# A four-layer graph and attention network on one core: layer 0's sources, keys and values beside the edge scatter, its queries beside the edge pass, additions two chunks back

**Profile.** The page is one execution under the profiler, slowest core; times in us unless marked ns, Lnnn a source line. Parts: engine busy times, 40 slices in busy tenths (PEclk is TensorE's granted clock), DMA queues, the critical chain, the costliest instruction groups (busy, mean ns, idle before and its releaser), DMA issues. The chain is left out here.

```text
span 8118.5 us, 71770 instructions
## 1 busy us (share of the span) xinstructions
PE 5715.8 (70%) x20790; PEld 3397.1 (42%) x20790; DVE 4422.6 (54%) x10830; ACT 1060.9 (13%) x2591; POOL 4144.5 (51%) x4069
## 2 busy tenths in 40 slices
PE   4866657746667668847676677395778888874886
PEld 3544333325544333336533344163443224333775
DVE  7575457773255545552255777776652884546111
ACT  1211101111110010011120122121001001001221
POOL 1776627733457737705362566205762774772232
PEclk9998556658988865669855899697889998665998
DMA  1100323325533423316432233203342774332554
GB/s 49 45 23 18 86 84 106 106 50 156 156 93 105 100 62 105 105 43 172 122 64 64 77 92 87 60 8 102 101 101 91 210 210 110 105 105 72 165 163 127
DMA packets 355848, 791.05 MB, mean 97 GB/s; under 512 B 96685, under 2 KB 212666, under 8 KB 341298
## 3 DMA queue, kind: packets, MB, share of 16 engines
q0 software_dynamic: 213504, 491.66, 24.4%
q1 hardware_dynamic: 141963, 294.80, 10.7%
HBM read 708.94 MB, written 77.24 MB: 97 GB/s over the span
## 5 line engine op out<-in xcount | busy, mean ns | idle before, releaser
L2095 PE MATMUL bank<-arena 128*125 128x256 f32 (+3 forms) x5824 | 2640.8, 554 | 919.6 <-DMA arena<-TAB,arena 422.5
L2078 POOL DMA_INDIRECT arena<-TAB,arena x2080 | 1988.3, 956 | 1393.8 <-DMA TAB<-arena 759.1
L2095 PEld LDWEIGHTS bank<-arena 128*125 128x125 f32 x5824 | 1123.0, 235 | 2389.8 <-DVE arena L2118 730.8
L2138 DVE TENSOR_TENSOR arena<-bank,arena 125x256 f32 (+3 forms) x2912 | 1359.9, 467 | 1345.3 <-PE bank L2095 1112.5
L2078 POOL DMA_INDIRECT arena<-TABa,arena x832 | 820.5, 986 | 647.5 <-DVEq L138 300.3
L2118 DVE TENSOR_SCALAR arena<-arena 128x125 f32<-128x125 f32 x2080 | 675.9, 325 | 35.1 <-DMA TAB<-arena 35.0
L1306 POOL DMA_INDIRECT SUM<-arena x192 | 307.9, 1604 | 622.4 <-DVE arena L1527 587.2
L1715 POOL DMA_INDIRECT REC<-arena x400 | 473.2, 1183 | 290.4 <-DVE arena L1933 168.9
L1357 PE MATMUL bank<-arena 128*128 128x256 f32 x2048 | 486.6, 394 | 131.4 <-DVE arena L1515 69.1
L1524 DVE TENSOR_TENSOR arena<-bank,arena 128x512 f32<-128x512 f32 x96 | 66.5, 693 | 926.8 <-PE bank L1371 926.8
L297 PE MATMUL bank<-arena 128*125 128x256 f32 (+4 forms) x1600 | 452.1, 430 | 134.8 <-issue 40.8
(11 more groups left out here) (493 smaller groups left out, 5777.5 us busy)
## 6 DMA issues: line engine op xcount, KB each, us to landing
arena<-L_ffn_pack SPq DMA_DIRECT2D x32, 2054.0 KB, 8.1
arena<-L_ffn_pack SPq DMA_DIRECT2D x64, 1026.0 KB, 5.4
arena<-TAB,arena POOLq DMA_INDIRECT x2080
arena<-DLR SPq DMA_DIRECT2D x52, 500.0 KB
arena<-SLR SPq DMA_DIRECT2D x31, 500.0 KB
arena<-TABa,arena POOLq DMA_INDIRECT x832
TAB<-arena SPq DMA_DIRECT2D x20, 625.0 KB
arena<-L_ffn_b SPq DMA_DIRECT2D x96, 128.0 KB, 5.5
```

What stands on the lines that cost most here:

```text
L2078: e.indirect_dma_start(out=m.G[k % RING][:, 0:m.width], out_offset=None, in_=m.table[:, :], in_offset=bass.IndirectOffsetOnAxis(ap=eidx[:, ...
L2095: e.matmul(ps[0:P, 0:m.full], m.S[k % SRING], m.G[k % RING], start=True, stop=True).then_inc(*put("pass_p", m.g, "summed", k))
L2138: e.tensor_tensor(o, banks.of(m.g, "added", k)[0:P, 0:m.full], o, ALU.add).then_inc(*put("pass_v", m.g, "added", k))
```

**Timings so far.**

| | us |
|---|---|
| median of 3 runs | 8123.23 (8112.95 to 8127.08) |
| the profiled execution | 8120.22 |
| its span | 8118.5 |
| busy: PE, DVE, POOL, ACT | 5715.8, 4422.6, 4144.5, 1060.9 |
| share of PE, DVE, POOL, ACT | 70%, 54%, 51%, 13% |

**Reference program.**

```python
xn = _layernorm(x)
x = x + _L0_gnn_ref(xn, ...) + _L0_mix_ref(xn[None], ...)[0]

def _L0_gnn_ref(x, edge_index, W, att_src, att_dst, bias, gamma, beta):
    h = (x @ W).reshape(n, H, C)
    a_src, a_dst = einsum(h, att_src), einsum(h, att_dst)
    alpha = leaky_relu(a_src[src] + a_dst[dst])        # loops are added to the edges
    alpha = exp(alpha - segment_max(alpha, dst)[dst])
    out = segment_sum(h[src] * alpha / (segment_sum(alpha, dst)[dst] + 1e-16), dst) + bias
    return layer_norm(out) * gamma + beta

def _L0_mix_ref(x, w_qkv, b_qkv, ...):
    q, k, v = split(x @ w_qkv + b_qkv)                 # 8 heads of 32
    k, v = _ln(k, kln_g, kln_b), _ln(v, vln_g, vln_b)  # per head
    out = q @ (k.T @ v / 3125)
    h = gelu((out + x) @ w1 + b1)
    return h @ w2 + b2 + x
```

**Patch.**

1. **Order in layer 0.** `l0_begin_dve` (the two additions on X) comes before fence 2. After it come `source_*`, `spread_*` (the first part of `logits_*`, now a function of its own) and `l0_keys_*`, all while GpSimd scatters; fence 3 is gone. `source_sp` no longer waits for TERMa: TABa and TERMa are counted apart, the gathers wait for TERMa, and DVE in `logits_dve` and the pass wait for TABa.
2. **Keys and values.** The heads' means are taken out of the weights and the bias once, so that a unit has no mean to subtract; keys and values are kept for ten tiles, and PE adds up a pair of units (`kvsum`) as soon as it is done, between the tiles of the next.
3. **Queries and the rest** of the mixing are steps beside layer 0's edge pass, on banks 4 to 7; the pass has banks 0 to 3.
4. **`add` two chunks back** in passes with heads (layers 0 and 2).
5. **`adx` lies as [6H, KC]** instead of [KC, 6H] in both layers: the casts write 416 contiguous values, the lookup reads with a step of 416 values.

```diff
@@ main sequence of DVE (the other engines alike)
         norm_dve(e, "n0")
+        l0_begin_dve(e)
         fence(e, 2)
-        l0_mix_dve(e)
-        fence(e, 3)
         source_dve(e, gats[0])
+        spread_dve(e, gats[0])
+        l0_keys_dve(e)
         r = rest(e, r + 1)
...
-        pass_dve(e, gats[0].run)
+        pass_dve(e, gats[0].run, [l0_queries_dve(e)])
...
@@ keys and values
+    def l0_keys_pe(e):
...
+        for u in range(len(UNITS) + 2):
+            if u < len(UNITS):
+                t0, k = UNITS[u]
+                lin_n_pe(e, g + "kv"[k], XT, 2, m0W[k], D, range(t0, t0 + 5), sem="mix_p", lo=0, hi=6)
+            if u > 2 and u % 2 == 1:
+                e.wait_ge(*of(g, "headed", u - 2))
+                for t in range(5 * (u // 2 - 1), 5 * (u // 2)):
+                    for k in range(2):
+                        ins = e.matmul(pair[k][0][:, 0:128], m0k[:, t % 10, k * 128:(k + 1) * 128],
+                                       m0v[:, t % 10, k * 128:(k + 1) * 128], start=(t == 0), stop=(t == T - 1))
+                ins.then_inc(*put("mix_p", g, "kvsum", u // 2 - 1))
...
+    def l0_keys_dve(e):
...
+                settle(e, e.tensor_reduce(s, v, AX, ALU.add), "mix_v")
+                settle(e, e.tensor_scalar(s, s, 1.0 / 32, None, ALU.mult), "mix_v")
+                settle(e, e.tensor_tensor(v, v, bcast(s, 32, 2), ALU.subtract), "mix_v", g, "weights", i)
...
@@ queries: PE at chunk c_0(ci) = 8 + 54 * ci and on
+            for oo in range(2):
+                yield c_0(ci) + 2 * oo
...
+            for k in range(2):
+                yield c_0(ci) + 8 + 2 * k
...
+            for oo in range(2):
+                yield c_0(ci) + 18 + 4 * oo
...
+            for j in range(w // P):
+                yield c_0(ci) + 30 + 4 * j
...
@@ pass_dve
-        for k in range(KC + 1):
+        lag = 2 if m.heads else 1
+        for k in range(KC + lag):
             upto(k)
             onehot(k + 2)
             if m.heads and k < KC:
                 weigh(k)
-            if k:
-                add(k - 1)
+            if k >= lag:
+                add(k - lag)
@@ source_sp
-        e.dma_start(rows(a.terms, P), a.asT).then_inc(*land("gat_t", a.g, "terms"))
-        e.wait_ge(*of(a.g, "terms"))
+        e.dma_start(rows(a.terms, P), a.asT).then_inc(*land("gat_u", a.g, "terms"))
@@ spread_dve (spread_act alike), logits_pe, logits_dve
-                e.tensor_copy(a.adx[:, :, n // 3, n % 3], banks.of(a.g, "adx", n)[0:P, 0:KC]).then_inc(
+                e.tensor_copy(a.adx[:, n, :], banks.of(a.g, "adx", n)[0:P, 0:KC]).then_inc(
...
-                                   a.adx[:, i * 16 + k].rearrange("p j s -> p (j s)"), start=True, stop=True)
+                                   a.adx[:, :, i * 16 + k], start=True, stop=True)
...
         hots(0)
+        e.wait_ge(*of(a.g, "table"))
```

More of the change, by code:

```diff
@@ L326, in unit_of @@
[L326 to L439, removed]
-            for k in range(2):
-                ins = e.matmul(pair[k][:, 0:128], kN[:, t, k * 128:(k + 1) * 128], vN[:, t, k * 128:(k + 1) * 128],
-                               start=(t == 0), stop=(t == T - 1))
-        ins.then_inc(*put("mix_p", g, "kvsum"))
@@ new lines, in l0_keys_sp @@
+    def l0_keys_sp(e):
+        e.dma_start(m0b2, vec_n("L0_mix_b2")).then_inc(*land("mix_b", "m0", "last"))
+        for i, name in enumerate(("wk0", "wv0")):
+            e.dma_start(m0W[i], mat(inp[name])).then_inc(*land("mix_w"))
+        for v, name in zip(m0b, ("bk0", "bv0")):
+            e.dma_start(v, vec_n(name)).then_inc(*land("mix_w"))
+        for v, name in zip(m0prm, ("kln_g", "kln_b", "vln_g", "vln_b")):
+            e.dma_start(v, vec_n("L0_mix_" + name)).then_inc(*land("mix_w", "m0", "loads"))
@@ new lines, in l0_queries_sp @@
+    def l0_queries_sp(e):
+        e.wait_ge(*of("n0", "turn", len(CH) - 1, 1))
+        e.wait_ge(*of("m0", "biased"))
+        e.dma_start(m0wq, mat(inp["wq0"])).then_inc(*land("mix_q"))
+        e.dma_start(m0w1, mat(inp["L0_mix_w1"])).then_inc(*land("mix_q"))
+        e.dma_start(m0w2, mat(inp["L0_mix_w2"])).then_inc(*land("mix_q"))
+        vec_t(e, m0bq, inp["bq0"]).then_inc(*land("mix_q"))
+        vec_t(e, m0b1, inp["L0_mix_b1"]).then_inc(*land("mix_q", "m0", "more"))
+    def l0_keys_pe(e):
+        g = "m0"
+        e.wait_ge(*of(g, "weights", 1))
+        pair = [banks.take(g, "kvs", k, **PAIR) for k in range(2)]
+        for ps, before in pair:
+            if before:
+                e.wait_ge(*of(*before))
+        for u in range(len(UNITS) + 2):
[9 more added lines that the diff above has]
+                ins.then_inc(*put("mix_p", g, "kvsum", u // 2 - 1))
@@ new lines, in l0_keys_act @@
+    def l0_keys_act(e):
+        g = "m0"
+        for u in range(len(UNITS) + 1):
+            if u < len(UNITS):
+                v, vv, tt, tv, s2, s3, gg, bb = unit0(u)
+                e.wait_ge(*of(g, "centred", u))
+                if u > 1:
+                    e.wait_ge(*of(g, "summed", u - 2))
+                e.activation(tt, v, ACT.Square).then_inc(*put("mix_s", g, "squared", u))
+            if u > 0:
+                s2, s3 = unit0(u - 1)[4:6]
+                e.wait_ge(*of(g, "spread", u - 1))
+                e.activation(s3, s2, ACT.Sqrt).then_inc(*put("mix_s", g, "std", u - 1))
@@ L3077, in sync_program @@
         fence(e, 1)
-        l0_mix_sp(e)
+        l0_keys_sp(e)
+        l0_queries_sp(e)
         fence(e, 2)
-        fence(e, 3)
         source_sp(e, gats[0])
```

301 lines of the change are left out of this document (157 added, 144 removed).

**After the run.** Change in run time: -1.5%.

| | us |
|---|---|
| before, median of 4 runs | 8125.15 (8112.95 to 8129.58) |
| changed, median of 4 runs | 8001.28 (7998.23 to 8006.92) |
| ratio | 0.9853 (0.9837 to 0.9868) |
| forecast | 7979 (7945 to 8050) |

The account below looks back on a forecast made before the run. It saw layer 0's ordering held by work independent of the scatter, layer 2's start by strided casts, passes by DVE's waits for PE and POOL's pace. Terms -59 - 17 + 3 - 41 - 30 = -144 gave 7979 us, range 7945 to 8050.

Parts of the forecast that it names:

- (3): Layer 0's edge pass: additions two back free some 28 us, queries beside it add DVE and PE work; +3 us.
- (6): The lookup's second factor, read with a step of 832 bytes instead of contiguously, costs nothing: 0 us.
- (1): Layer 0's ordering starts at 767.4 instead of 826.5, as source, casts and keys run beside the scatters: -59 us.
- row of 7.08 us: Layer 0's scatters: one takes 7.08 us instead of 0.97 while DVE adds 125x6400 from SBUF to SBUF.
- + 2.2 + 0.3: Layer 0, behind POOL's scatters: landing 2.2 us and issue 0.3 until the ordering starts at 767.4.
- Rival B: Layer 0: keys end last, at 779 instead of 744, and the pass grows by 30 us; 8020 us, chance 0.13.
- (2): Layer 0's logits: DVE's one-hots start when piece 0 is there, so piece 2 goes out earlier; -17 us.
- rival D: Layer 0's pass becomes bound by PE at a low clock: 718 instead of 547, +171; 8147 us, chance 0.03.
- (4): Layer 2's start: SyncE rests 13.3 us earlier and contiguous casts at PE's pace save 28; together -41 us.
- rival A: Lookups of layers 0 and 2: the strided read costs 4.7 ns per element, +80; 8060 us, chance 0.15.
- (5): Layer 2's pass: additions two back take 0.57 us off each wait above its floor; -30 us.
- Rival C: Layer 2's pass: additions two back bring nothing, as PE's backlog ends last; 8009 us, chance 0.09.

Follow-up runs that it names:

- experiment 5: Changed kernel with a plain semaphore instruction instead of GpSimd's drain at the rest behind the scatters: 8002.2 us.
- experiment 6: Changed kernel with layer 0's queries and what follows them run ahead of the pass, not beside it: 8067.3 us.
- experiment 9: Kernel before with one edit alone, additions two chunks back in the passes of layers 0 and 2: 8097.6 us, ratio 0.9962.
- experiment 1: Changed kernel with additions one chunk back again in layers 0 and 2: 8042.5 us.
- experiment 10: Kernel before, unedited, run once more for a second profile of layer 2's pass: 8114.5 us in one run.
- experiment 4: Changed kernel with each addition in the passes of layers 0 and 2 waiting only for the addition before it: 7953.6 us, ratio 0.9783.

**Why the prediction was right, and where its sum was off.**

The sign held, and so did the mechanisms of the large terms: the new order, the casts and layer 2's pass. Those of two small terms did not: the 28 us of layer 0's pass in (3) and the free lookup in (6). The time lies within the range and 4 us inside the forecast's own, 7945 to 8005. The sum was -144; the pair of profiles has -113 and the medians -124, and the misses of 9 us and more all lie on the dear side. Term by term:

(1) **Start of the ordering**, -59 forecast, -50.1 measured. The gain in POOL's own end, 6 us, holds in size: the last scatter started at 761.4 to 764.9 in nine of the ten other profiles of this order and at 766.7 in one (769.5 to 769.9 in three of the old); the profiled execution of the change, with 767.5, was a poor one, and that is 3.5 of the 9 us missed. The row of 7.08 us was the right one to follow: the two additions on X stretched a scatter each again, to 7.62 and 6.55 us. The step that failed is "+ 2.2 + 0.3": behind the landing GpSimd drains, and that takes 6.7 us (experiment 5), which puts the interval at 8.9 instead of 3.5. Before, the drain lay under `source_*` (771 to 826), so no row of the kernel before showed it. Rival B didn't come: the keys ended at 733 and not at 744, of which 6.6 us are that DVE stood for 5.4 us and not 7.6 in each of the three places, and PE's clock from 620 to 733 was 0.79 and not 0.5.

(2) **Logits of layer 0**, -17 forecast. Piece 2 goes out at +23.8, inside the +22 to +32. With the ordering 1.2 shorter and the rest 3.5 longer it is -16.7. That the loop behind kept its length is right only within such 4 us: all fourteen profiles have it at 271.7 to 276.3, whatever the order.

(3) **Pass of layer 0**, +3 forecast, +11.8 measured. I took 28 us for the additions two back as if DVE's waits for PE were all time lost. They weren't: POOL was at 538 of 547, and alone the edit brings 0 to 2.5 (experiments 6, 9). With the queries beside it, the waits at the additions fell by 18.3 and not by 28, and 16 came back at the one-hots. I had POOL's floor as a bound, but applied it to the sum of both effects and not to the 28 alone. What the edit does bring is shelter for the queries: they cost some 13 us and not 25. The clock was 0.82, above 0.66, as the argument against rival D wanted, and D didn't come: PE's 1072 matmuls took 410.6 us where the 832 of before took 424.0.

(4) **Start of layer 2**, -41 forecast. The rest came 13.4 earlier (13.3). The casts gave 31.8 instead of 28: 24 on DVE, with as many on ACT, took 14.07, so one goes by each 0.293 us and not each 0.378. DVE's stand back to back at 0.59 each, and ACT waits for PE: the pace is DVE's own and not PE's 0.378, as the prediction had it. This part alone is -45.2.

(6) **The lookup's second factor**, 0 forecast. This is the step that was wrong in kind: I chose the row of PE's loads against that of DVE's casts, and the operand that moves through PE follows neither. It pays 45 ns for 48 columns, 0.94 ns each, a fifth of rival A's 4.7. On the path that is some 9 us in layer 2 (14 pieces at 15.50 us instead of 14.83), of the +10.6 in the stretch, and nothing that shows in layer 0. So rival A was right in kind and four to five times too dear in size. The strided loads of the earlier trace rows are of f32 values 64 to 128 bytes apart and say nothing about bfloat16 operands that stream.

(5) **Pass of layer 2**, -30 forecast, -21.4 in this pair, -26 by all profiles (experiments 1, 9, 10). Mechanism and size held: all of DVE's waits together fell by 30.0 us and its busy time rose by 6.8, which the sum didn't have. Its waits for PE are 38 us, near the 40 expected, but only 8.6 of them at the additions. Rival C is refuted: DVE's row was the bound, which experiment 4 shows from the other side.

Of the 31 us between the sum and the pair of profiles, 9 are term (1), 9 term (3), 6 the two parts of layer 2's start with the lookup and 9 term (5), with 2 back from the rest.

**What to carry to other kernels.**

Before counting an engine's wait as a gain, put the next engine's floor (busy time plus issue) under that very stretch, for each effect alone: a wait that another engine's pace fills is worth nothing by itself, but it may be what lets you put other work there. An instruction should wait for the write that it must follow, not for the last one of its engine: the 0.21 us before each of 832 additions were worth 48 us. And lay out a matrix that one engine writes by rows and another reads by columns in pairs of bfloat16: here both then ran at full pace (216 ns against 215, and 593 against 592).

**What the runs showed of the hardware.**

- A drain on GpSimd directly behind indirect transfers, all of them already landed, took 6.7 us (8.9 to 2.2 from the last scatter to the first transfer).
- A cast of 416 values from PSUM to bfloat16 in SBUF took DVE 2.29 us in single values 48 bytes apart, 2.36 at 96 bytes, and 0.59 in pairs as in longer runs.
- A streamed bfloat16 operand of 48 columns took 215 to 221 ns up to a step of 8 bytes and 260 to 268 from 32 bytes on.
- DVE's products from SBUF to SBUF hold up GpSimd's indirect transfers. In the changed kernel (timeline of DVE and POOL, in the keys):

```profile
656.24 1.49 DVE L446 TENSOR_TENSOR arena<-arena 125x1280 f32<-125x1280 f32 x1
656.29 2.27 POOL L1672 DMA_INDIRECT REC<-arena  x1 [0.31 <-issue]
657.76 1.49 DVE L447 TENSOR_TENSOR arena<-arena 125x1280 f32<-125x1280 f32 x1
658.87 1.23 POOL L1672 DMA_INDIRECT REC<-arena  x1 [0.30 <-issue]
...
661.92 0.96 POOL L1672 DMA_INDIRECT REC<-arena  x1 [0.30 <-issue]
```

Of the 164 scatters from 530 us on, 131 have no addition or product of 125x1280 or more from SBUF to SBUF beside them, and 126 of these took 0.96 to 0.99 us; of the 33 that have one, 32 took 1.21 to 7.62, those beside products of 125x1280 up to 2.27, those beside the two additions of 125x6400 7.62 and 6.55. The Trainium skill ("SBUF — State Buffer", Who interferes with whom) infers for a tensor_tensor with both inputs in SBUF that descriptor making is not held up; these rows say otherwise, and the measurement decides.
